# Attention stage: values copied out by ScalarE, small products in another order, output projection in three one-pass products, loads two pairs ahead

### What is the reference?

```python
b, n, _ = tokens.shape          # 8, 512
sim = jnp.einsum('bhid,bhjd->bhij', q, k)        # 16 heads of 64
sim = jnp.tanh(sim / SOFTCLAMP) * SOFTCLAMP      # 50
sim = sim * DIM_HEAD ** (-0.5)
attn = jax.nn.softmax(sim, axis=-1)
out = jnp.einsum('bhij,bhjd->bhid', attn, v)
out = out.transpose(0, 2, 1, 3).reshape(b, n, HEADS * DIM_HEAD)
return out @ Wo                 # 1024 x 256
```

### What does the change do?

- ScalarE, and no more VectorE, copies a pair's product with the values from PSUM to `raw`, after the first exp of the next pair.
- The uses stand in another order: "sums" are followed by the first "spread" that needs them three places later; one "spread" and both "sums" change places, `rec_both` gets two slots, and the bank of "sums" is released after the whole chain on the reciprocal.
- The quotient is written to PSUM, and from there VectorE makes a rounded `o` and a rest `o_lo`. `wo` is split likewise, once, at the start, by VectorE.
- "out" is 24 one-pass products of 128x128 by 128x256 in place of 8 float32 ones.
- `qk` and `vs` have two slots and not four; loads go two pairs ahead, and `wo` is loaded after the second q and k.

```diff
     with ExitStack() as ctx:
         s = Space(nc, ctx, "attn")
...
-        wo = s.sb("wo", [P, PAIRS, D])
+        wo, wo_lo = s.sb("wo", [P, PAIRS, D], F32R), s.sb("wo_lo", [P, PAIRS, D], F32R)
         gamma = s.sb("gamma", [P, 2, PAIRS])
         scale = s.sb("scale", [P, PAIRS])
-        qk = s.sb("qk", [P, 4, 2, SEQ])
-        vs = s.sb("vs", [P, 4, GT, P])
+        qk = s.sb("qk", [P, 2, 2, SEQ])
+        vs = s.sb("vs", [P, 2, GT, P])
         qT, qT_lo = s.sb("qT", [P, 2, SEQ], F32R), s.sb("qT_lo", [P, 2, SEQ], F32R)
         kT, kT_lo = s.sb("kT", [P, 2, SEQ], F32R), s.sb("kT_lo", [P, 2, SEQ], F32R)
         pr = s.sb("pr", [P, 2, 2, GT, SEQ])
         total = s.sb("total", [P, PAIRS, 2, SEQ])
         raw = s.sb("raw", [P, PAIRS, SEQ])
-        o = s.sb("o", [P, PAIRS, SEQ])
-        rec = s.sb("rec", [P, SEQ])
-        rec_both = s.sb("rec_both", [P, SEQ], F32R)
+        o, o_lo = s.sb("o", [P, PAIRS, SEQ], F32R), s.sb("o_lo", [P, PAIRS, SEQ], F32R)
+        wo_raw = raw[:, 0:PAIRS // 2].rearrange("p a n -> p (a n)").rearrange("p (q d) -> p q d", q=PAIRS)
+        rec_both = s.sb("rec_both", [P, 2, SEQ], F32R)
...
-        later = [((0, 0), "spread", 0), ((0, 1), "spread", 1), ((1, 0), "spread", 2), ((1, 1), "spread", 3),
-                 ((2, 0), "sums", 1), ((3, 0), "spread", 4), ((3, 1), "spread", 5), ((4, 0), "spread", 6), ((4, 1), "spread", 7),
-                 ((5, 0), "out", 0), ((5, 1), "out", 1), ((6, 0), "out", 2), ((6, 1), "out", 3)]
-        own = [((7, 0), "sums", 0)]
+
+        order = [((0, 0), "spread", 1, 1), ((0, 1), "spread", 2, 1), ((1, 0), "sums", 1, 1), ((1, 1), "spread", 3, 1),
+                 ((2, 1), "spread", 4, 1), ((3, 0), "spread", 5, 1), ((3, 1), "spread", 6, 1), ((4, 0), "spread", 7, 1),
+                 ((4, 1), "out", 0, 1), ((5, 0), "out", 1, 1), ((5, 1), "out", 2, 1), ((6, 0), "sums", 0, 0),
+                 ((6, 1), "out", 3, 1), ((7, 1), "spread", 0, 0)]
+        FIRST_USE = 11
 
         def use_at(n, slot, half):
 
-            for k, (place, what, which) in enumerate(later + own):
+
+            for k, (place, what, which, old) in enumerate(order):
                 if place == (slot, half):
-                    if isinstance(n, int) and n == 0:
-                        return (what, n, which, k - len(later), (k - len(later)) % 2) if k >= len(later) else None
-                    return what, (n if k >= len(later) else n - 1), which, USES * n + (k - len(later)), (k - len(later)) % 2
+                    number = USES * n + (k - FIRST_USE)
+                    if isinstance(n, int) and n == 0 and old:
+                        return ("none", n, which, number, (k - FIRST_USE) % 2) if k > FIRST_USE else None
+                    return what, (n - 1 if old else n), which, number, (k - FIRST_USE) % 2
             return None
 
         def epilogue(step):
-            for k, (place, what, which) in enumerate(later):
-                step(what, BATCH - 1, which, USES * BATCH + (k - len(later)), (k - len(later)) % 2)
+            for k, (place, what, which, old) in enumerate(order[:FIRST_USE + 2]):
+                step(what if old else "none", BATCH - 1, which, USES * BATCH + (k - FIRST_USE), (k - FIRST_USE) % 2)
...
-                        if not (isinstance(n, int) and n == BATCH - 1 and p >= PAIRS - 4):
-                            coming = (n, p + 4) if p < 4 else (n + 1, p - 4)
+                        if not (isinstance(n, int) and n == BATCH - 1 and p >= PAIRS - 2):
+                            coming = (n, p + 2) if p < PAIRS - 2 else (n + 1, p + 2 - PAIRS)
                             wait_at(sp, k_turned, m + 1, ready)
                             load_qk(*coming)
                             wait_at(sp, pv_ready, m + 3, ready)
                             load_v(*coming)
                         if p == 7 and not (isinstance(n, int) and n == 0):
-                            wait_at(sp, px_free, USES * n + 2, ready)
+                            wait_at(sp, px_free, USES * n + 4, ready)
                             store(n - 1)
 
                 load_qk(0, 0)
                 sp.dma_start(gamma[:], gamma_dram).then_inc(landed, 16)
                 load_v(0, 0)
-                for p in range(1, 4):
-                    load_qk(0, p)
-                    load_v(0, p)
-                sp.dma_start(wo[:], wo_dram).then_inc(wo_landed, 16)
+                load_qk(0, 1)
+                sp.dma_start(wo_raw, wo_dram).then_inc(wo_landed, 16)
+                load_v(0, 1)
...
-                def keep_raw(n, p):
-                    m = PAIRS * n + p
-                    wait_at(dve, pv_ready, m + 3, ready)
-                    if not (isinstance(n, int) and n == 0):
-
-                        wait_at(dve, divided, m + (1 - PAIRS), ready)
-                    dve.tensor_copy(raw[:, p, :], pO[:]).then_inc(raw_kept, 1)
-
                 def use(what, n, which, number, bank):
                     wait_at(dve, px_psum, number + 1, ready)
-                    if what == "sums":
-                        dve.reciprocal(rec[:], px[:, bank, :]).then_inc(rec_made, 1)
+                    if what == "none":
+                        dve.wait_ge(px_free, number + 2)
+                        dve.sem_inc(px_free, 1)
+                    elif what == "sums":
+                        rec, both = px[:, bank, :], rec_both[:, which, :]
+                        dve.reciprocal(rec, rec).then_inc(rec_made, 1)
                         wait_at(dve, rec_made, 2 * n + which + 1, ready)
+                        dve.tensor_copy(both, rec).then_inc(rec_rounded, 1)
+                        wait_at(dve, rec_rounded, 2 * n + which + 1, ready)
+                        dve.scalar_tensor_tensor(out=both, in0=both.bitcast(F32), scalar=second[:, 0:1], in1=rec,
+                                                 op0=ALU.mult, op1=ALU.add).then_inc(rec_ready, 1)
+                        wait_at(dve, rec_ready, 2 * n + which + 1, ready)
                         dve.sem_inc(px_free, 1)
-                        dve.tensor_copy(rec_both[:], rec[:]).then_inc(rec_rounded, 1)
-                        wait_at(dve, rec_rounded, 2 * n + which + 1, ready)
-                        dve.scalar_tensor_tensor(out=rec_both[:], in0=rec_both[:].bitcast(F32), scalar=second[:, 0:1], in1=rec[:],
-                                                 op0=ALU.mult, op1=ALU.add).then_inc(rec_ready, 1)
                     elif what == "spread":
                         wait_at(dve, raw_kept, PAIRS * n + which + 1, ready)
-                        dve.tensor_tensor(o[:, which, :], raw[:, which, :], px[:, bank, :], ALU.mult).then_inc(divided, 1)
-                        wait_at(dve, divided, PAIRS * n + which + 1, ready)
+                        m1 = PAIRS * n + which + 1
+                        dve.tensor_tensor(px[:, bank, :], raw[:, which, :], px[:, bank, :], ALU.mult).then_inc(divided, 1)
+                        wait_at(dve, divided, m1, ready)
+                        dve.tensor_copy(o[:, which, :], px[:, bank, :]).then_inc(o_high, 1)
+                        wait_at(dve, o_high, m1, ready)
+                        dve.tensor_tensor(o_lo[:, which, :], px[:, bank, :], o[:, which, :].bitcast(F32), ALU.subtract
+                                          ).then_inc(o_ready, 1)
+                        wait_at(dve, o_ready, m1, ready)
                         dve.sem_inc(px_free, 1)
...
-                            keep_raw(*((n, p - 1) if p else (n - 1, PAIRS - 1)))
...
+                dve.wait_ge(wo_landed, 16)
+                dve.tensor_copy(wo[:], wo_raw).then_inc(wo_high, 1)
+                dve.wait_ge(wo_high, 1)
+                dve.tensor_tensor(wo_lo[:], wo_raw, wo[:].bitcast(F32), ALU.subtract).then_inc(wo_ready, 1)
                 over_batches(dve, batch)
-                keep_raw(BATCH - 1, PAIRS - 1)
+                use(*use_at(BATCH - 1, PAIRS - 1, 1))
                 epilogue(use)
...
+
+                def keep_raw(n, p):
+                    m = PAIRS * n + p
+                    wait_at(act, pv_ready, m + 3, ready)
+                    if not (isinstance(n, int) and n == 0):
+
+                        wait_at(act, divided, m + (1 - PAIRS), ready)
+                    elif p == 0:
+                        act.wait_ge(wo_ready, 1)
+                    act.activation(raw[:, p, :], pO[:], ACT.Copy).then_inc(raw_kept, 1)
...
+                            if not a and not (isinstance(n, int) and m == 0):
+                                keep_raw(*((n, p - 1) if p else (n - 1, PAIRS - 1)))
 
                 act.sem_inc(tanh_ready, 2)
                 over_batches(act, batch)
+                keep_raw(BATCH - 1, PAIRS - 1)
...
                 def use(what, n, which, number, bank):
+                    if what == "none":
+                        pe.wait_ge(px_psum, number)
+                        pe.sem_inc(px_psum, 1)
+                        return
...
```

(40 more changed lines are left out.)

### What does the profiler show before the change?

The page is one execution under the profiler, slowest core; times in us unless marked ns, Lnnn a source line. Parts: engine busy times, 40 slices in busy tenths (PEclk is TensorE's granted clock), DMA queues, the critical chain, the costliest instruction groups (busy, mean ns, idle before and its releaser), DMA issues. The chain is left out here.

```text
span 2599.6 us, 50421 instructions
## 1 busy us (share of the span) xinstructions
PE 2126.9 (82%) x14924; PEld 1485.1 (57%) x14924; DVE 1589.6 (61%) x2541; ACT 1190.0 (46%) x1396; POOL 1157.1 (45%) x710
## 2 busy tenths in 40 slices
PE   4399967999769999999996459994879934999968
PEld 2299966777624444445444249994655513666646
DVE  8633335767558667866674943333765577666667
ACT  2022215666569767777681112221324424666622
POOL 1145435777758666766672124442011231444400
PEclk8599988999889999999998669997989965999989
DMA  7799934666665443443330759974201100100001
GB/s 238 297 291 304 266 73 147 192 202 187 192 120 94 81 81 73 89 83 77 66 74 17 284 180 301 303 210 97 65 22 57 57 16 25 33 28 28 25 29 49
DMA packets 513027, 328.37 MB, mean 126 GB/s; under 512 B 278816, under 2 KB 479904, under 8 KB 500256
## 3 DMA queue, kind: packets, MB, share of 16 engines
q1 hardware_dynamic: 494496, 301.95, 39.8%
q0 software_dynamic: 18432, 25.18, 5.0%
HBM read 230.60 MB, written 100.66 MB: 127 GB/s over the span
## 5 line engine op out<-in xcount | busy, mean ns | idle before, releaser
L1199 POOL TENSOR_TENSOR attn_total<-attn_total,attn_pr 128x1024 f32<-128x1024 f32 x128 | 308.0, 2406 | 156.6 <-ACT attn_pr L1221 148.0
L1216 ACT ACTIVATE attn_pr<-attn_pS 128x1024 f32<-128x1024 f32 x256 | 248.1, 1019 | 184.8 <-PE attn_pS L1243 184.1
L1257 PE MATMUL attn_pO<-attn_pr,attn_vs 128*64 128x512 f32 x1024 | 250.4, 609 | 14.1 <-DVE attn_raw L1126 6.9
L1221 ACT ACTIVATE attn_pr<-attn_pr 128x2048 f32<-128x2048 f32 x128 | 244.9, 1914 | 9.8
L892 POOL TENSOR_TENSOR heads_rn<-heads_ss,const_minus_half 128x16 f32<-128x16 f32 x64 | 208.2, 3266 | 77.2 <-DVE heads_ss L848 76.9
L654 PE MATMUL moe_b_pH<-moe_b_xgT,moe_b_w 128*128 128x128 f32 x1536 | 186.1, 280 | 0.0
L654 PE MATMUL moe_a_pH<-moe_a_xgT,moe_a_w 128*128 128x128 f32 x1536 | 185.0, 279 | 0.0
L654 PEld LDWEIGHTS moe_b_pH<-moe_b_xgT,moe_b_w 128*128 128x128 f32 x1536 | 177.4, 194 | 7.9 <-issue 7.9
L1195 POOL TENSOR_TENSOR attn_total<-attn_pr 128x1024 f32<-128x1024 f32 x64 | 153.9, 2405 | 61.6 <-ACT attn_pr L1221 61.3
L654 PEld LDWEIGHTS moe_a_pH<-moe_a_xgT,moe_a_w 128*128 128x128 f32 x1536 | 176.2, 193 | 7.9 <-issue 7.9
L961 PE MATMUL heads_pc<-heads_w,heads_xT 128*128 128x512 f32 x384 | 152.9, 398 | 9.3 <-DVE heads_xT_lo L841 9.3
(11 more groups left out here) (433 smaller groups left out, 4777.4 us busy)
## 6 DMA issues: line engine op xcount, KB each, us to landing
moe_a_w<-in_w SPq DMA_DIRECT2D x48, 1024.0 KB, 6.1
qkv<-heads_qkv SPq DMA_DIRECT2D x96, 512.0 KB, 3.3
moe_b_w<-in_w SPq DMA_DIRECT2D x48, 1024.0 KB, 6.2
attn_qk<-qkv SPq DMA_DIRECT2D x256, 128.0 KB, 3.1
attn_vs<-qkv SPq DMA_DIRECT2D x64, 256.0 KB, 2.9
moe_a_w<-in_w SPq DMA_DIRECT2D x48, 256.0 KB, 8.8
moe_b_w<-in_w SPq DMA_DIRECT2D x48, 256.0 KB, 8.6
all_x<-x SPq DMA_DIRECT2D x16, 512.0 KB, 6.3
```

The lines of the kernel that those rows point to most:

```text
L1199: pool.tensor_tensor(total[:, p], total[:, p], pr[:, b, :, j, :], ALU.add).then_inc(added, 1)
L1216: act.activation(pr[:, p % 2, :, j, :], pS[:, j % 2], ACT.Tanh).then_inc(tanh_ready, 1)
L1221: act.activation(keys, keys, ACT.Exp, scale=CLAMP * DH ** -0.5).then_inc(exp_ready, 1)
L1257: last = pe.matmul(pO[rows, :], vs[:, p % 4, j, rows], pr[:, p % 2, v, j, :], start=(j == 0), stop=(j == GT - 1))
```

### What were the times without the change?

| | before |
|---|---|
| median of 3 runs | 2605.01 us |
| profiled execution, its time | 2601.28 us |
| its span | 2599.6 us |
| attention stage: first score product to last output product | 734.25 to 1419.1 us |
| PE busy | 2126.9 us (82%) |
| DVE busy | 1589.6 us (61%) |
| ACT busy | 1190.0 us (46%) |
| POOL busy | 1157.1 us (45%) |

### What did the forecast say?

ScalarE and TensorE together were taken to limit attention, with each "out" and "sums" on top. Terms of -26-20-5+23+18+4 = -6 us gave about 2599 us, 8 times in 10 between 2576 and 2630 us.

### Did it help?

The edit cost 2.1% of the run time.

The changed kernel takes 2659.19 us (median, 2657.44 to 2661.35), the kernel before beside it 2606.91 us: a ratio of 1.0211, 95% interval 1.0187 to 1.0234. It is 52 us slower. The profiled execution of the changed kernel has a span of 2659.6 us.

The account below looks back on a forecast made before the run.

Parts of the forecast that it names:

- VectorE's lag with turned q and k: Attention, the pair with "sums" and the next: VectorE gets behind 2 to 3 us a sequence, +18 us.
- no room to catch up: Attention, loads two ahead: q and k issued mid-pair, wanted at the next pair's start, so VectorE cannot catch up; no size.
- The prediction's way to the other side: Attention: VectorE limits pairs with two spreads, holding up TensorE 5 us a sequence beyond the sum; 2635 us, no own chance.
- The wait for the reciprocal: Attention: the "spread" after a "sums" no longer waits for the reciprocal, which cost 26.3 us; -26 us.
- An "out": Attention's output product: about 2.9 us in place of 3.72, 0.8 us for each of 32, -20 us.
- The start: Attention's first scores waited for wo, which now leaves behind fewer loads but is split afterwards: about -5 us.
- ScalarE's copy: Attention: a new copy of 0.59 us, bare in four to five pairs of eight, +23 us.
- The tail: End of the last sequence in attention: four chained quotients more, +4 us.

### Why was the prediction wrong?

The main cause. VectorE was put behind in two ways at once. Each of 64 quotients became a chain of three operations of about 0.69 us in place of one, and with two slots the load of q and k stood behind a wait for TensorE's product with the values. With the quotient back in one operation (the rest left out of the output, TensorE's work kept) the kernel took 2593.2 us in place of 2659.2; with the load of q and k put ahead of that wait 2610.8 us; with both 2554.4 us. Together they cost 104.8 us. Everything else in the change is worth 48 us on the good side (2554.4 for 2602.0 us, ratio 0.9821).

The step that failed is the size of one term. The forecast, 2599 us, put VectorE's lag with turned q and k at 2 to 3 us a sequence, 18 us in all, and counted the loads two ahead only as "no room to catch up", without a price. Measured, a sequence took 92.1 us, and 76.9 us without the long quotient and the late loads: 15 us a sequence. Late loads are a cost by themselves: the kernel before, with nothing but two slots and loads two ahead, took 2630.7 us for 2603.5. The prediction's way to the other side, a VectorE that becomes the limit with two quotients and late q and k, named this mechanism. It put 5 us a sequence on top of the 2 to 3 of the sum, half of what it was, and with 2635 us stayed under the measured time.

Why the size was off: the 2 to 3 us were set without VectorE's operations being followed in order. Its busy share, 61% before and after, shows nothing of the lag. What costs is a row of operations between two hand-overs to TensorE. Two such rows come in nearly every sequence of the changed kernel. In the first, VectorE works for 13.0 us on the reciprocal chain, turn q, one quotient and turn k, and TensorE waits 4.94 us for the keys. In the second, q and k land at 1022.4 us, then VectorE works 9.4 us on turn, quotient, turn, quotient, and only then may the output product start. That last wait, 4.43 us in this sequence and 27.7 us between 780 and 1400 us, was in no term: the first "out" follows the last "spread" in the next place, before as after, but before it waited for one operation (0.6 us between 780 and 1380 us) and now for three.

TensorE's clock made both waits dearer, and no term had that either. Behind each of them the granted clock was 0.50 to 0.52 (1.2 GHz) for over 3 us, and 1.00 between them; an "out" there took 4.53 us for 3.05. By the rows of one sequence this is some 4.2 us (an estimate), with the two waits 13.6 of the 15 us. With the short quotient and the early load the granted clock was 1.00 from 780 to 1340 us, in the changed kernel 0.94.

Point by point, the other terms:

- The wait for the reciprocal, 26 us, was to go. It went; no such wait is left between 780 and 1400 us.
- An "out" was to take 2.9 us, for 20 us in all. At the full clock its products came 0.118 us apart, and from its start to the next scores it was 3.01 us for 3.65: 32 x 0.64 = 20 us. So the size was right at that clock, and with the short quotient and the early load all 28 ahead of the tail took 3.0 to 3.1 us. In the changed kernel itself six of the 28 took 4.5 us, at the lower clock, which took back half of the gain.
- The start was to gain 5 us by an earlier wo. It gained 7.7 us (726.57 for 734.25 us).
- ScalarE's copy was to cost 23 us, 0.63 us in four to five pairs of eight. A copy took 0.58 us. In the first sequence, without uses, a pair went from 7.5 to 8.0 us; in later ones, with VectorE out of the way, pairs with spreads alone took 8.1 us where the quickest of before took 7.8 to 7.9. By these rows the term was too large; no run had the copy alone.
- The tail was to cost 4 us. From the last product with the values to the last addition it was 39.4 us (1432.95 to 1472.3) for 34.3 (1385.2 to 1419.5): 5 us. About right.

So the forecast of the gains was too small and not too large: without VectorE's term and the tail it makes 26 + 20 + 5 - 23 = 28 us, and the runs show 48 us. What the other 20 us are was not tried by a run and stays open; the rows offer the smaller copy and the start, the pairs after a reciprocal that had lagged in the kernel before (9.6 and 12.2 us, where the undisturbed ones of that kernel take 7.8), and the granted clock, which was 0.98 in the kernel before from 780 to 1340 us and 1.00 in the one with both costs taken out.

### What carries over to other kernels?

Before work is added to an engine that is busy 60% of the time, write down its row of operations between two hand-overs, with the moment when its first input can land, and compare that row with the time between the hand-overs; the share tells nothing of it. When slots are cut, look at what a queue's program waits for ahead of each load: here an unrelated wait stood in front of the urgent load, and with the load that is not urgent put behind instead, at no cost in memory, 48 us came back. Add to a wait of TensorE what its clock may cost behind it: look at the granted clock right after the wait. A run that changes values can change the path of a later stage, so read such a run in the window of its own stage, or keep its values near: doubled values sent the next block's router into a branch that took 114 us more.

### What did the runs show of the hardware?

The step that adds the reciprocal's rest got shorter when its source moved to PSUM, which no term had. The kernel before, VectorE's rows on `rec_both` from 780 to 1380 us (ns: least, median, most):

```profile
L1134 DVE CAST attn_rec_both<-attn_rec x14: 426/428/2632, 798.7 to 1331.9; 128x512 fp32r<-128x512 f32 x14
L1136 DVE SCALAR_TENSOR_TENSOR attn_rec_both<-attn_rec_both,attn_second,attn_rec x14: 751/2658/2882, 799.2 to 1332.4; 128x512 fp32r<-128x512 f32 x14
```

The changed kernel, the same two over its whole stage:

```profile
L1133 DVE CAST attn_rec_both<-attn_px x16: 691/692/693, 785.6 to 1444.3; 128x512 fp32r<-128x512 f32 x16
L1135 DVE SCALAR_TENSOR_TENSOR attn_rec_both<-attn_rec_both,attn_second,attn_px x16: 746/747/748, 786.3 to 1445.1; 128x512 fp32r<-128x512 f32 x16
```

With both inputs in SBUF and GpSimd adding beside it, the second operation took 0.75 us at best and 2.66 us in the median; with one input in PSUM it is 0.75 us every time. The two of the 14 that took 0.75 us, at 799.18 and 1332.36 us, began 0.07 and 0.05 us before an addition of GpSimd did. In the tail of the kernel before, at 1397 us, with GpSimd idle, the same form took 0.75 us. This agrees with the Trainium skill, page "SBUF — State Buffer", section "Who interferes with whom": a VectorE instruction with two SBUF inputs contends with a GpSimd instruction that reads SBUF, and one with at most one SBUF input, outside the two-port modes, does not. The copy shows the other side: 0.43 us from SBUF when free, up to 2.63 us when not, and a steady 0.69 us from PSUM.

One-pass products of 128x128 by 256 columns followed each other 0.118 us apart, with weight loads of 0.19 us alongside them; from 1458 to 1462 us, after waits of TensorE of 4.3 and 4.0 us, the granted clock was 0.50 (1.2 GHz) and they were 0.21 us apart; from 947 to 951 us it was 1.00 (2.4 GHz). Within a sequence it went the same way: from 1028 to 1032 us TensorE stood still and the granted clock was 1.00, the first products of the "out" at 1032.06 us came 0.12 to 0.20 us apart, those from 1032.5 to 1035.7 us 0.21 us apart (granted clock 0.52 from 1032.5 to 1036 us), and from 1035.9 us on again 0.12 us apart.
